# A gated cross-attention and feed-forward kernel: score banks in two pairs, P V's results in a shared ring, and new orders of work

### What is the reference?

```python
xn = layernorm(ctx, gm, bm); ln = layernorm(_layernorm(x), gl, bl)
q = heads(ln @ Wq) / scale                      # scale = 64 ** -0.5
k, v = heads(split(concat([xn, ln]) @ Wkv))     # 512 rows of keys and values
attn = softmax(q @ k.T)
x = x + tanh(g_xattn) * (merge(attn @ v) @ Wout)
n = _layernorm(x)
h = act_quant(n) @ weight_quant(w1).T           # 512 -> 2048
h = silu(depthwise_conv1d(h, conv_w, conv_b))   # three taps along the tokens
out = x + tanh(g_ffn) * (act_quant(h) @ weight_quant(w2).T)   # 2048 -> 512
```

### What does the change do?

The ring shrinks to four banks, the scores get two pairs of banks, and P V's results take places in the ring. The second rounding (`second_quant`) moves from VectorE to GpSimd. Of the middle taps of the convolution ScalarE keeps parts 0 and 4; GpSimd now has 1, 2, 3, 5, 6 and 7. The lists of all engines are reordered and begin at another step; of TensorE's and GpSimd's the new ones are shown, of the others nothing (their functions are the same but for the bank of P V).

```diff
-GEN = 5
-SIMS = 1
+GEN = 4
+SIMS = 2
...
-        pv_ps = pb("pv_ps", [P, 512])
...
+            ("k", 3, 2, sig.k_lo, DT, 4), ("pv", 3, 3, sig.oT_lo, PAIRS, 4), ("f2", 0, 5, sig.out_ready, TT, 1),
+            ("f1", 4, 4, sig.conv_ready, CT, 10), ("f1", 5, 4, sig.u_ready, FCH, 6), ("f2", 1, 5, sig.out_ready, TT, 2),
+            ("f1", 6, 4, sig.u_ready, FCH, 7), ("f1", 7, 4, sig.u_ready, FCH, 8), ("wo", 0, 3, sig.x1_ready, TT, 1),
+            ("xT", 0, 1, sig.zT_ready, 8, 6), ("wo", 1, 3, sig.x1_ready, TT, 2), ("xT", 1, 1, sig.zT_ready, 8, 8),
+            ("v", 0, 1, sig.v_lo, KT, 1), ("v", 1, 1, sig.v_lo, KT, 2), ("pv", 0, 2, sig.oT_lo, PAIRS, 1),
+            ("pv", 1, 2, sig.oT_lo, PAIRS, 2), ("k", 0, 1, sig.k_lo, DT, 1), ("q", 0, 1, sig.q_lo, 2, 1),
+            ("amax", 0, 4, sig.am2_ready, 1, 1), ("d1", 0, 3, sig.dq1_ready, 1, 1), ("q", 1, 1, sig.q_lo, 2, 2),
+            ("s2", 0, 4, sig.sc2_ready, 1, 1), ("k", 1, 1, sig.k_lo, DT, 2), ("v", 2, 1, sig.v_lo, KT, 3),
+            ("ctxT", 0, 0, sig.zT_ready, 8, 2), ("f1", 0, 3, sig.conv_ready, CT, 2), ("f1", 1, 3, sig.u_ready, FCH, 2),
+            ("ctxT", 1, 0, sig.zT_ready, 8, 4), ("v", 3, 1, sig.v_lo, KT, 4), ("f1", 2, 3, sig.u_ready, FCH, 3),
+            ("k", 2, 1, sig.k_lo, DT, 3), ("pv", 2, 2, sig.oT_lo, PAIRS, 3), ("f1", 3, 3, sig.u_ready, FCH, 4),
+            ("pad", 33, None, None, 0, 0), ("pad", 34, None, None, 0, 0), ("pad", 35, None, None, 0, 0),
...
-        AJ, PJ = (0, 2, 4, 6), (1, 3, 5, 7)
+        AJ, PJ = (0, 4), (1, 2, 3, 5, 6, 7)
...
-            def mean(i):
-
+            def mean(i, t, used):
+
+                if free := slot_free(t, used):
+                    pe.wait_ge(*free)
                 pe.wait_ge(sig.wabs_ready, 2 * i + 2)
+                ps = gen[:, used % GEN, 0:1]
                 if i:
                     pe.wait_ge(sig.wmean_ready, i)
                 for part in range(2):
-                    mm = nc.tensor.matmul(pv_ps[:, S + i:S + i + 1], ones[:, :], wsum[:, 2 * i + part:2 * i + part + 1],
+                    mm = nc.tensor.matmul(ps, ones[:, :], wsum[:, 2 * i + part:2 * i + part + 1],
                                           start=(part == 0), stop=(part == 1))
                 mm.then_inc(sig.wsum_psum, 1)
+                pe.wait_ge(sig.wmean_ready, i + 1)
...
-                if due(PAIRS * b + pair):
-                    pe.wait_ge(sig.oT_lo, PAIRS * b + pair)
+                if free := bank_free(b, "pv", pair):
+                    pe.wait_ge(*free)
+                ps = bank("pv", pair)[:, 0:S]
                 for kt in range(KT):
-                            mm = nc.tensor.matmul(pv_ps[DH * h:DH * h + DH, 0:S], vv[:, k, kt, c:c + DH], pT[:, pair % 2, hl, KT * h + kt, :],
+                            mm = nc.tensor.matmul(ps[DH * h:DH * h + DH, :], vv[:, k, kt, c:c + DH], pT[:, pair % 2, hl, KT * h + kt, :],
...
             def iteration(t, par):
+                if live(t, 2):
+                    k(t - 2, 3)
+                if live(t, 3):
+                    pv(t - 3, 3, 1 - par)
+                if live(t, 5):
+                    f2(t - 5, 0, 0)
+                    f2(t - 5, 0, 1)
+                if live(t, 4):
+                    f1(t - 4, 4)
+                if live(t, 5):
+                    f2(t - 5, 0, 2)
+                    f2(t - 5, 0, 3)
+                if live(t, 4):
+                    f1(t - 4, 5)
+                if live(t, 5):
+                    f2(t - 5, 1, 0)
+                if live(t, 2):
+                    sim(t - 2, 4)
+                if at(t, 2):
+                    mean(1, t, 6)
+                if live(t, 2):
+                    sim(t - 2, 5)
+                if at(t, 3):
+                    weight_transposes(t, 6)
+                if live(t, 5):
+                    f2(t - 5, 1, 1)
+                if live(t, 4):
+                    f1(t - 4, 6)
+                if live(t, 5):
+                    f2(t - 5, 1, 2)
+                    f2(t - 5, 1, 3)
+                if live(t, 4):
+                    f1(t - 4, 7)
+                if live(t, 3):
+                    wo(t - 3, 0)
+                if live(t, 1):
+                    xT(t - 1, 0)
+                if live(t, 3):
+                    wo(t - 3, 1)
+                if live(t, 1):
+                    xT(t - 1, 1)
+                    v(t - 1, 0)
+                    v(t - 1, 1)
+                if live(t, 2):
+                    pv(t - 2, 0, par)
+                    pv(t - 2, 1, par)
+                if live(t, 1):
+                    k(t - 1, 0)
                     q(t - 1, 0)
+                if live(t, 4):
+                    amax(t - 4)
+                if live(t, 2):
+                    sim(t - 2, 6)
+                    sim(t - 2, 7)
+                if live(t, 3):
+                    first_units(t - 3)
+                if live(t, 1):
+                    q(t - 1, 1)
+                if live(t, 4):
+                    second_scales(t - 4)
+                if live(t, 1):
+                    k(t - 1, 1)
+                    v(t - 1, 2)
                 if live(t, 0):
                     ctxT(t, 0)
+                if live(t, 3):
+                    f1(t - 3, 0)
+                if live(t, 1):
+                    sim(t - 1, 0)
+                    sim(t - 1, 1)
+                if live(t, 3):
+                    f1(t - 3, 1)
+                if live(t, 0):
                     ctxT(t, 1)
+                if live(t, 1):
+                    v(t - 1, 3)
                 if live(t, 3):
                     f1(t - 3, 2)
                 if live(t, 1):
+                    k(t - 1, 2)
+                if at(t, 1):
+                    mean(0, t, 31)
+                if live(t, 2):
+                    pv(t - 2, 2, par)
                 if live(t, 3):
                     f1(t - 3, 3)
                 if live(t, 1):
                     sim(t - 1, 2)
                     sim(t - 1, 3)
...
-                nc.scalar.activation(oT_h[:, pair, :], pv_ps[:, 0:S], ACT.Copy, scale=1.0 / P_SC).then_inc(sig.oT_hi, 1)
+                nc.scalar.activation(oT_h[:, pair, :], bank("pv", pair)[:, 0:S], ACT.Copy, scale=1.0 / P_SC).then_inc(sig.oT_hi, 1)
...
-            def second_quant(b, i):
-                if i == 0 and due(TT * b):
-                    dve.wait_ge(sig.f2_psum, TT * b)
-                dve.wait_ge(sig.h_scaled, 4 * b + i + 1)
-                nc.vector.tensor_scalar(hq[:, 2 * i:2 * i + 2, :, :], z[:, 2 * i:2 * i + 2, :, :], MAGIC, MAGIC, ALU.add, ALU.subtract) \
-                    .then_inc(sig.hq_ready, 1)
...
+            def second_quant(b, i):
+                if i == 0 and due(TT * b):
+                    pool.wait_ge(sig.f2_psum, TT * b)
+                pool.wait_ge(sig.h_scaled, 4 * b + i + 1)
+                nc.gpsimd.tensor_scalar(hq[:, 2 * i:2 * i + 2, :, :], z[:, 2 * i:2 * i + 2, :, :], MAGIC, MAGIC, ALU.add, ALU.subtract) \
+                    .then_inc(sig.hq_ready, 1)
...
                     ctx_deviation(t)
                 if live(t, 4):
                     middle_tap(t - 4, 7)
+                if live(t, 1):
+                    kv_lo(t - 1, 2)
+                    kv_lo(t - 1, 3)
                 if live(t, 3):
                     x1_deviation(t - 3)
                 if live(t, 2):
@@ -1475,27 +1468,34 @@
                 if live(t, 4):
                     hidden_scaled(t - 4, 0)
                     hidden_scaled(t - 4, 1)
+                    second_quant(t - 4, 0)
                 if live(t, 2):
                     probs_lo_pool(t - 2, 6)
                 if live(t, 4):
                     hidden_scaled(t - 4, 2)
+                    second_quant(t - 4, 1)
+                if live(t, 3):
+                    middle_tap(t - 3, 1)
+                if live(t, 4):
+                    second_quant(t - 4, 2)
+                if live(t, 3):
+                    middle_tap(t - 3, 2)
+                if live(t, 4):
                     hidden_scaled(t - 4, 3)
+                if live(t, 1):
+                    probs_lo_pool(t - 1, 1)
+                if live(t, 4):
+                    second_quant(t - 4, 3)
                 if live(t, 0):
                     x_deviation(t)
                 if live(t, 3):
                     middle_tap(t - 3, 3)
+                    middle_tap(t - 3, 5)
                 if live(t, 0):
                     kv_lo(t, 0)
                     kv_lo(t, 1)
+                if live(t, 3):
+                    middle_tap(t - 3, 6)
             iterations(pool, iteration)
```

More of the change, by code:

```diff
@@ L421, in iteration @@
                     load_projection(0)
+                if live(t, 1):
+                    load_x(t - 1)
+                if live(t, 3):
+                    transpose_hi(t - 3, 4)
+                    transpose_lo(t - 3, 4)
+                if live(t, 4):
+                    quant_transpose(t - 4)
+                if live(t, 3):
+                    transpose_hi(t - 3, 5)
+                    transpose_lo(t - 3, 5)
```

(302 more changed lines are left out.)

205 lines of the change are left out of this document (19 added, 186 removed).

### Where does the old version spend its time?

The page is one execution under the profiler, slowest core; times in us unless marked ns, Lnnn a source line. Parts: engine busy times, 40 slices in busy tenths (PEclk is TensorE's granted clock), DMA queues, the critical chain, the costliest instruction groups (busy, mean ns, idle before and its releaser), DMA issues. The chain is left out here.

```text
span 2109.7 us, 42478 instructions
## 1 busy us (share of the span) xinstructions
PE 1976.9 (94%) x13834; PEld 1116.6 (53%) x13896; DVE 1967.1 (93%) x3603; ACT 1757.1 (83%) x3498; POOL 972.2 (46%) x1000
## 2 busy tenths in 40 slices
PE   0989999999999999999999999999999999999865
PEld 0455555555555555555555555555555555555432
DVE  2598999999999999999999999999999999999987
ACT  2957998988998889889998988998889889998741
POOL 2322544455445445554544455445445554544343
PEclk9999999999999999999999999999999999999977
DMA  6336555565656455556455564655555556554530
GB/s 229 95 66 128 98 104 105 103 121 101 121 108 111 100 107 110 111 114 121 101 106 103 103 121 101 124 114 105 98 112 107 114 107 121 103 107 83 100 65 20
DMA packets 621752, 225.13 MB, mean 107 GB/s; under 512 B 584672, under 2 KB 584672, under 8 KB 621024
## 3 DMA queue, kind: packets, MB, share of 16 engines
q1 hardware_dynamic: 618928, 214.04, 52.1%
q10 hardware_dynamic: 2608, 8.39, 1.1%
HBM read 62.96 MB, written 16.78 MB: 38 GB/s over the span
## 5 line engine op out<-in xcount | busy, mean ns | idle before, releaser
L789 ACT ACTIVATE probs<-sim_ps,nmax 128x512 f32<-128x512 f32 x512 | 349.0, 691 | 150.3 <-DVE nmax L1110 115.4
L1463 POOL TENSOR_TENSOR p_split<-probs,p_split 128x1024 f16<-128x1024 f32 x96 | 212.8, 2217 | 357.7 <-ACT p_split L813 319.9
L1450 POOL TENSOR_TENSOR late<-late,sc 128x1024 f32<-128x1024 f32 x128 | 321.1, 2530 | 101.2 <-ACT sc L881 101.2
L1110 DVE TENSOR_REDUCE nmax<-sim_ps 128x2 f32<-128x1024 f32 x256 | 310.8, 1214 | 17.9 <-PE sim_ps L521 15.4
L635 PE MATMUL gen<-xqT,wT 128*128 128x256 bf16 x2048 | 264.7, 276 | 12.8 <-DVE late L1220 8.4
L1433 POOL TENSOR_SCALAR late<-late,cw,cb 128x256 f32<-128x256 f32 x256 | 155.1, 614 | 231.9 <-issue 216.7
L644 PE MATMUL gen<-wT,late 128*128 128x512 bf16 x962 | 243.0, 385 | 11.3 <-DVE late L1180 7.7
L635 PEld LDWEIGHTS gen<-xqT,wT 128*128 128x128 bf16 x2048 | 191.9, 99 | 94.9 <-issue 54.6
L1125 DVE SCALAR_TENSOR_TENSOR p_split<-probs,rinv,p_split 128x512 f16<-128x512 f32 x320 | 224.2, 740 | 5.4 <-ACT p_split L801 5.1
L801 ACT ACTIVATE p_split<-probs,rinv 128x512 f16<-128x512 f32 x320 | 212.2, 714 | 6.3 <-DVE rinv L1117 6.3
L472 PE MATMUL gen<-wkv_h,kvT_h 128*128 128x512 f16 x512 | 195.9, 383 | 2.3 <-DVE wT L1080 2.3
(11 more groups left out here) (135 smaller groups left out, 5057.2 us busy)
## 6 DMA issues: line engine op xcount, KB each, us to landing
cin<-in_ctx SPq DMA_DIRECT2D x32, 512.0 KB, 4.5
xin<-in_x SPq DMA_DIRECT2D x32, 512.0 KB, 4.3
late<-in_x SPq DMA_DIRECT2D x32, 512.0 KB, 4.4
out<-late SPq DMA_DIRECT2D x64, 256.0 KB, 2.1
pT<-p_split SPq DMA_TRANSPOSE x512, 3.3
late<-in_L_ffn_w ACTq DMA_DIRECT2D x1, 4096.0 KB, 18.0
wT<-in_L_xattn_Wkv SPq DMA_DIRECT2D x1, 2048.0 KB, 16.3
late<-in_L_ffn_w ACTq DMA_DIRECT2D x1, 2048.0 KB, 10.6
```

The lines of the kernel that those rows point to most:

```text
L789: nc.scalar.activation(probs[:, s % 2, h, :], sim_ps[:, s % SIMS, h, :], ACT.Exp, bias=nmax[:, s % 2, h:h + 1], scale=1.0, accum_out=psums ...
L1110: nc.vector.tensor_reduce(nmax[:, s % 2, :], sim_ps[:, s % SIMS, :, :], AX.X, ALU.max, negate=True).then_inc(sig.max_ready, 1)
L1450: nc.gpsimd.tensor_tensor(silus(i), silus(i), rows(), ALU.mult) \
L1463: nc.gpsimd.tensor_tensor(p_split[:, s % 2, 1, :], probs[:, s % 2, :, :].rearrange("p h n -> p (h n)"), p_split[:, s % 2, 0, :], ALU.subtr ...
```

### What were the times without the change?

| | before |
|---|---|
| time, median of three | 2110.83 us |
| profiled execution, time / span | 2111.52 / 2109.7 us |
| TensorE busy (PE) | 1976.9 us, 94% |
| VectorE busy (DVE) | 1967.1 us, 93% |
| ScalarE busy (ACT) | 1757.1 us, 83% |
| GpSimd busy (POOL) | 972.2 us, 46% |
| the first 240 us: PE / DVE busy | 174.4 / 160.5 us |
| from 1980 us to the end: PE / DVE / POOL busy | 75.4 / 106.1 / 49.2 us |
| longest waits of PE in total, all but the first a few times each | 43.0 us (once, at the start), 20.6, 12.6, 8.7, 8.4 us |

### What was predicted before the run?

TensorE, busy 477.2 of 480 us, was taken to set the pace, VectorE close behind. 2110.8 us less 24 (tiling changes), less 5 (TensorE's idle time), plus 5 (slower rounding in the drain) gave about 2087 us, range 2062 to 2122.

### Did it help?

Change in run time: +11.2%.

The changed kernel takes 2346.82 us (median of four, 2345.55 to 2348.16) against 2110.95 us for the kernel before: 1.1117 times as long, 95% interval 1.1098 to 1.1136. The forecast was 2087 us.

The account below looks back on a forecast made before the run.

Parts of the forecast that it names:

- ScalarE and GpSimd have room: Steady part: GpSimd could take the second rounding and two more taps, going from about 30 to some 43 us of 60.
- The price of a rounding: Second rounding on GpSimd: up to 2.4 us each, estimated from the 614 ns of its 256-column tap; some 10 us per batch.
- What VectorE was to gain: VectorE loses the second rounding: 129 us, or 4.0 us per batch, more than it needs to keep up with TensorE.
- The tiling step: TensorE's order: 14 changes of tiling instead of 22, at about 0.09 us each; 0.75 us per batch, 24 us over 32.
- The stated way to the other side: TensorE waits for readers of the four-bank ring and GpSimd's roundings, 1.1 us per batch: about 2121 us; chance of slower 0.19.

### Why was the prediction wrong?

The prediction was that TensorE sets the pace, that fewer changes of tiling save it 24 us, that VectorE gains 4 us per batch from the rounding, that GpSimd has room for it, and that the time becomes 2087 us. The measured time is 2346.82 us.

**The main cause is the length of the rounding on GpSimd.** The changed kernel with each rounding of 3.81 us on GpSimd replaced by one fill of 0.95 us (constants written, nothing read) took 2099.85 us. With each replaced by four such fills, 3.80 us, and all else as it was, it took 2376.97 us. With the four fills, and no operation of GpSimd reading SBUF in its long work any more, it took 2327.78 us. The length alone is thus enough for 217 of the 236 us, whatever GpSimd reads.

A second loss overlaps with it: the holds, operations of VectorE with two inputs in SBUF that end only after an operation of GpSimd that had begun ahead of them. With the rounding put back on VectorE, so without its length on GpSimd, the new orders took 2298.48 us, and 2100.13 us once GpSimd's long work read no SBUF. Either loss alone costs most of the 236 us, and they do not add up.

The failed step is "ScalarE and GpSimd have room": GpSimd is busy 354 of 480 us even now, but its share of busy time does not tell what stands in line behind its work. The new list puts the four roundings between the scaling of one batch's hidden values and most of the next batch's middle taps (the middle one of the three taps of the convolution), and the two use the same memory: a middle tap waits for the rounded values of the batch before. The timeline of GpSimd in the changed kernel, over one batch (L1433 is the scaling, L1440 the rounding, L1416 the middle tap):

```profile
988.99 5.23 POOL L1433 TENSOR_TENSOR late<-late,sc 128x1024 f32<-128x1024 f32 x2 [4.91 <-ACT sc L887]
994.19 3.63 POOL L1440 TENSOR_SCALAR late<-late 128x1024 bf16<-128x1024 f32 x1
...
1002.25 4.20 POOL L1440 TENSOR_SCALAR late<-late 128x1024 bf16<-128x1024 f32 x1
1006.68 1.11 POOL L1416 TENSOR_SCALAR late<-late,cw,cb 128x256 f32<-128x256 f32 x2 [0.24 <-POOL late L1440]
1007.75 3.63 POOL L1440 TENSOR_SCALAR late<-late 128x1024 bf16<-128x1024 f32 x1
...
1017.34 4.06 POOL L1440 TENSOR_SCALAR late<-late 128x1024 bf16<-128x1024 f32 x1
...
1034.51 2.17 POOL L1416 TENSOR_SCALAR late<-late,cw,cb 128x256 f32<-128x256 f32 x2
...
1057.01 5.22 POOL L1433 TENSOR_TENSOR late<-late,sc 128x1024 f32<-128x1024 f32 x2 [4.92 <-ACT sc L887]
```

and what leads from its first middle tap (1006.68) to the next scaling, from the timelines of VectorE (the taps that wait for it, the first maximum over the channels) and ScalarE (the scale):

```profile
1007.82 1.64 DVE L1192 SCALAR_TENSOR_TENSOR late<-late,cw 128x256 f32<-128x256 f32 x2 [2.16 <-POOL late L1416]
...
1044.50 2.28 DVE L1223 TENSOR_REDUCE amaxc<-late 128x128 f32<-128x2048 f32 x1
```

```profile
1056.55 0.38 ACT L887 ACTIVATE sc<-gen 128x256 f32<-128x256 f32 x1
```

GpSimd goes from the first scaling through two roundings to the first middle tap, and VectorE waits for it until 1007.82: 18.8 us. From there VectorE works down its list almost without a pause (busy 45.22 of 45.58 us) to 1053.40, with the maximum over the channels near its end. 3.6 us later, after the scale, comes the next scaling, before which GpSimd has stood idle for 4.9 us. The circle closes after 68.02 us (1057.01 - 988.99). So the first two roundings lie on it, and some 5 us of holds in VectorE's list: in this batch two low halves of the probabilities took 5.34 us instead of 1.40, and the taps at 1007.82 took 1.64 instead of 0.87. For the middle taps behind the last two roundings VectorE does not wait here. Without GpSimd's reads it does: there GpSimd goes through all four roundings to the middle tap that VectorE waits for (110.6 us of such waits in all, 62.5 in the changed kernel), and TensorE waits 127.3 us for rounded values (32.0 in the changed kernel). That one way round is nearly as long as the other fits that the two losses do not add up.

In the kernel before two such scalings are 60.74 us apart:

```profile
1035.67 4.78 POOL L1450 TENSOR_TENSOR late<-late,sc 128x1024 f32<-128x1024 f32 x2 [2.81 <-ACT sc L881]
1096.41 4.79 POOL L1450 TENSOR_TENSOR late<-late,sc 128x1024 f32<-128x1024 f32 x2 [2.82 <-ACT sc L881]
```

With one fill for a rounding they are 60.05 us apart. 32 batches at 7.28 us more are 233 us, of 236 measured. Any step of a batch comes round at this distance, so it does not show the circle by itself: that the rounding's length sets the time is shown by the runs, the way round is read from the trace, and its other steps were not shortened one by one.

**The price of a rounding was too low.** It was taken as up to 2.4 us from GpSimd's tap, 614 ns for 256 columns; it measured 3.81 us on average and 3.62 us at the least. GpSimd comes to about 50 us per batch (1604.3 / 32), not 43. That made the loss larger. No run had roundings of 2.4 us; by the circle above, two of them in place of 3.63 and 4.20 us would leave about 65 us per batch (an estimate), still over the 60.7 of before, so the step that failed is the one above. The Trainium skill, GPSIMD Engine Reference, section 4.1 (Engine selection), says that GpSimd's operations with one input are "roughly line-rate" beside VectorE's; this case's trace does not agree: 3.62 us at the least for 1024 columns, against 0.68 us for the same rounding undisturbed on VectorE.

**What VectorE was to gain did not show.** The subtraction of 129 us was right: with no reads of GpSimd to hold it, VectorE's busy time was 1835.9 us, 131 us under before. In the changed kernel 207 us of holds took more than that back (2042.9 us); that holds cost anything was no part of the prediction. Taking them away alone made it 19 us faster, and it was still 217 us slower than before, as the four roundings then set the time. Where VectorE is the fullest engine they cost more: with the rounding put back on VectorE it was busy 97% of a steady stretch, and the time fell by 198 us, from 2298.48 to 2100.13 us, once GpSimd's long work read no SBUF. The Trainium skill, SBUF — State Buffer, section "SBUF: two separate sides", says that VectorE and GpSimd share a pair of ports, "an exclusive lock, not a bandwidth split", which a VectorE operation with two SBUF inputs needs against a GpSimd operation that reads SBUF. The trace agrees: two such operations went from 1.4 to 5.34 us beside GpSimd's reads, and beside fills alone they took 744 ns each.

**The tiling step held.** With one fill for a rounding TensorE was busy 474.86 us for 3420 matmuls, before 477.23 us for 3395. By the 432 recorded matmuls of a batch (13834 / 32) that is 60.0 against 60.7 us, 0.74 us less per batch where 0.75 was forecast, or 24 us in all; over the whole span its busy time fell by 26.0 us (1976.9 to 1950.9). The two kernels that kept this and lost neither to GpSimd's length nor to holds, the one with one fill and the one with the rounding on VectorE and no reads, were only about 11 us faster than before. TensorE's idle time in a steady 480 us was 5.1 us in the one with one fill against 2.8 before, which is some 9 us over 32 batches and took part of the gain; the fill and the drain were not taken apart.

**The stated way to the other side was half right.** It had TensorE waiting for GpSimd's roundings and for readers of the ring of four banks, and put 1.1 us per batch on all its waits; the batch became 7.3 us longer. The roundings were the cause, but mostly by way of the middle taps and VectorE: TensorE itself waited 32.0 us in all for rounded values. The ring costs nothing that was seen: both kernels at 2100 us have it. TensorE's waits for readers of the ring (74.1 us in all for VectorE's product of the feed-forward part) follow from the same wait: in the batch above that product starts at 1010.18, behind the taps for which VectorE waited until 1007.82.

### What carries over to other kernels?

An engine that is half idle has room only where nothing that comes round again waits for it: before work goes to it, follow one batch through its list, add the new time between what it receives and what it hands on, and compare the whole circle with the batch's time. Price the operation on that engine with its own shape and types: four times a smaller one of another kind gave 2.4 us here, and 3.81 us was measured. And of VectorE and GpSimd, count which operations read two tensors from SBUF: a new order can make them meet where the old one did not.

### What did the runs show that was not expected?

- The kernel before has no hold of its low halves of the probabilities: the longest of the 320 on VectorE was 752 ns, with GpSimd busy 46% of the span. In the changed kernel the longest was 2819 ns. The rounding of the kernel before on VectorE, which reads one tensor, did vary, from 0.68 to 2.89 us with a mean of 1.01. In which orders they meet could not be told from the lists; the kernel with one fill for a rounding has the changed lists and meets little of it (752 ns on average).
- A fill of 1024 columns on GpSimd takes 0.95 us in float32 and in bfloat16, a quarter of the rounding's time. With fills for all of GpSimd's long work VectorE's low halves of the probabilities took 744 ns on average. Not everything on VectorE runs undisturbed beside fills: with fills for the rounding alone, the tiny operation that makes a scale of the first feed-forward product (128x2, L1172 there) took up to 2.03 us where it took 0.21 us in the changed kernel; why was not tried.
- TensorE's busy time over the span rose, from 1976.9 to 2030.9 us, though it has fewer changes of tiling. In the batch above, behind a wait of 2.83 us, the granted clock from 1011.00 to 1016.20 was 0.50, the lower of its two levels (1.2 of 2.4 GHz), and its matmuls of 512 columns started 0.43 us apart where 0.22 is usual. What this adds to the batch was not taken apart.

```profile
1011.00 0.59 PE L476 MATMUL gen<-kvT_h,wkv_h 128*128 128x512 f16 x1 [2.83 <-DVE late L1186]
1011.38 0.63 PE L477 MATMUL gen<-kvT_l,wkv_h 128*128 128x512 f16 x1
1011.81 0.63 PE L478 MATMUL gen<-kvT_h,wkv_l 128*128 128x512 f16 x1
1012.24 0.63 PE L476 MATMUL gen<-kvT_h,wkv_h 128*128 128x512 f16 x1
```

- The rounding moved alone in the kernel before cost more (2448.55 us) than in the changed one (2346.82 us): there ScalarE waited 302.5 us for four values that stood behind the roundings in GpSimd's list. That this wait makes the difference is read from the trace and was not tested.
